# Low parts of the convolution and head weights: a negated copy by ScalarE and an accumulating DMA in place of a VectorE subtraction

## What was changed

For weight planes 0 and 1 of the first sweep's chunks 2 to 7, and for the eight halves of wv, wk, wq and wo, the subtraction on VectorE (on GpSimd for wo) goes. After the high part ScalarE makes a second copy of the raw value with scale -1 into the fp32r tile of the low part, which leaves minus the high part there, and a DMA on GpSimd's queue adds the raw value to that tile, from SBUF to SBUF. In the first sweep ScalarE does both for chunk c+1 before planes 3 and 2 of chunk c, and VectorE mixes x of chunk c+1 before the low parts of planes 3 and 2 of chunk c. TensorE and the next load of the staging buffer wait for the DMA (`added`). The high parts of wv move ahead of split_c(2) and those of wk ahead of evacuate(4).

```diff
+HEAD_WEIGHTS = ("wv", "wk", "wq", "wo")
+FIRST_ADDED = 2
+ADDED = [n for n, (kind, i) in enumerate(JOBS) if kind in HEAD_WEIGHTS or (kind == "kv" and i >= FIRST_ADDED)]
...
     def lo_parts(n):
 
+        return len(PIECES) - (n in ADDED) if n < CC else 1
+
+    def hi_parts(n):
+
         return len(PIECES) if n < CC else 1
...
+    def raw_part(n):
+
+        hi, lo = parts(n)
+        return (raw(n)[:, 1:3, :], lo[:, 0:2, :]) if n < CC else (raw(n), lo)
+
+    def wait_lo(eng, n):
+
+        if n in ADDED:
+            eng.wait_ge(added[n], 16)
+        if JOBS[n][0] not in HEAD_WEIGHTS:
+            eng.wait_ge(lo_done[n], lo_parts(n))
+
...
             elif before is not None:
-                sp.wait_ge(lo_done[before], lo_parts(before))
+                wait_lo(sp, before)
...
+        def add_raw(n):
+            pool.wait_ge(minus_hi, ADDED.index(n) + 1)
+            wait_loaded(pool, n)
+            src, dst = raw_part(n)
+            nc.gpsimd.dma_start(dst, src, accum_op=ALU.add).then_inc(added[n], 16)
+
...
-        pool.wait_ge(lo_done[JOB["wq", 1]], 1)
-        for i in range(2):
-            split_lo(JOB["wo", i])
+        for n in ADDED[0:CC - FIRST_ADDED]:
+            add_raw(n)
+        for n in ADDED[CC - FIRST_ADDED:]:
+            add_raw(n)
...
+        def write_minus_hi(n):
+            src, dst = raw_part(n)
+            copy(dst, src, -1.0).then_inc(minus_hi, 1)
...
+            if n in ADDED:
+                write_minus_hi(n)
...
-        for c in SPLIT:
-            split_x(c)
-            for i in range(len(PIECES)):
-                split_piece(c, i)
+        split_x(0)
+        split_piece(0, 0)
+        split_piece(0, 1)
+        split_piece(0, 2)
+        split_x(1)
+        split_piece(1, 0)
+        for c in range(1, CC):
+            if c >= 2:
+                split_x(c)
+            if c + 1 < CC:
+                split_piece(c + 1, 0)
+                write_minus_hi(c + 1)
+            split_piece(c, 1)
+            split_piece(c, 2)
...
         hi_q(7)
+        split_hi(JOB["wv", 0])
+        split_hi(JOB["wv", 1])
         split_c(2)
         split_c(3)
-        split_hi(JOB["wv", 0])
-        split_hi(JOB["wv", 1])
+        for n in range(JOB["wk", 0], JOB["wq", 0]):
+            split_hi(n)
         evacuate(4)
-        split_hi(JOB["wk", 0])
+        split_hi(JOB["wq", 0])
         evacuate(5)
-        split_hi(JOB["wk", 1])
+        split_hi(JOB["wq", 1])
         split_c(4)
         split_c(5)
-        for n in range(JOB["wq", 0], JOB["wo", 1] + 1):
+        for n in range(JOB["wo", 0], JOB["wo", 1] + 1):
             split_hi(n)
...
+        mix_x(2)
         for c in range(2, CC):
-            mix_x(c)
             mix_w(c)
-            split_chunk(c)
+            split_x(c)
+            if c + 1 < CC:
+                mix_x(c + 1)
+            split_piece(c, 1)
+            split_piece(c, 2)
         mix_w(JOB["q", 0])
...
-        split_lo(JOB["wv", 0])
-        split_lo(JOB["wv", 1])
         finish_conv(4)
-        split_lo(JOB["wk", 0])
         finish_conv(5)
-        split_lo(JOB["wk", 1])
         v_out(0)
         v_out(1)
         split_c(4)
         split_c(5)
-        for i in range(2):
-            split_lo(JOB["wq", i])
         v_out(2)
...
-                        pe.wait_ge(lo_done[n], i + 1)
+                        if i == 0 and n in ADDED:
+                            pe.wait_ge(added[n], 16)
+                        else:
+                            pe.wait_ge(lo_done[n], i + 1 - (n in ADDED))
                         for f in groups:
                             last = products(sweep, c, f, run, PASSES[2:3])
                 elif sweep == 0:
 
                     pe.wait_ge(x_lo, NTH[c] + 1)
-                    pe.wait_ge(lo_done[n], 1)
+                    pe.wait_ge(added[n], 16)
                     for f in groups[0:2]:
                         products(sweep, c, f, PLANE_ORDER[0:2])
```

More of the change, by code:

```diff
@@ L220, in emit @@
     hi_done = sem("weights_hi")
-    lo_done = [sem(f"{kind}{i}_lo") for kind, i in JOBS]
+    minus_hi = sem("weights_minus_hi")
+    added = {n: sem(f"{JOBS[n][0]}{JOBS[n][1]}_added") for n in ADDED}
+    lo_done = {n: sem(f"{JOBS[n][0]}{JOBS[n][1]}_lo") for n in range(len(JOBS)) if JOBS[n][0] not in HEAD_WEIGHTS}
     conv_used, acc_done = sem("conv_chunk_used"), sem("conv_acc_done")
@@ L305, in lo_parts, with raw_hi_count, mixed_hi_count @@
     def lo_parts(n):
+        return len(PIECES) - (n in ADDED) if n < CC else 1
+    def hi_parts(n):
         return len(PIECES) if n < CC else 1
     def split_count(n):
-        return sum(lo_parts(i) for i in range(n + 1) if not is_whole(i))
+        return sum(hi_parts(i) for i in range(n + 1) if not is_whole(i))
+    def raw_part(n):
[6 more added lines that the diff above has]
+            eng.wait_ge(lo_done[n], lo_parts(n))
+    def raw_hi_count(c):
+        return 3 * c + 1 if c < 2 else 3 * c - 1
+    def mixed_hi_count(c, i):
+        return 3 * c + i + 1 + (1 <= c < CC - 1)
     def pieces(n):
-        before = split_count(n - 1) if n else 0
-        return [(slice(run[0], run[-1] + 1), before + i + 1) for i, run in enumerate(PIECES)]
+        counts = [raw_hi_count(n)] + [mixed_hi_count(n, i) for i in (1, 2)]
+        return [(slice(run[0], run[-1] + 1), count) for run, count in zip(PIECES, counts)]
     def chunks_used(kind, c):
@@ L716, in split_chunk @@
         def split_chunk(c):
[L717 to L720, removed]
+            split_x(c)
+            for i in range(len(PIECES) - lo_parts(c), len(PIECES)):
+                split_piece(c, i)
         def lo_q(c):
@@ L1019, in wait_chunk @@
                 wait_x_split(pe, c)
-            n = JOB["q" if sweep else "kv", c]
-            pe.wait_ge(lo_done[n], lo_parts(n))
+            wait_lo(pe, JOB["q" if sweep else "kv", c])
         def convolve(sweep):
@@ L1153, in add_out @@
             if s % (HP // 2) == 0 and HI in rows:
-                pe.wait_ge(lo_done[JOB["wo", s // (HP // 2)]], 1)
+                wait_lo(pe, JOB["wo", s // (HP // 2)])
             for c in rows:
@@ L1222, in _ @@
         for kc in range(KC):
-            pe.wait_ge(lo_done[JOB["wv", kc]], 1)
+            wait_lo(pe, JOB["wv", kc])
         for g in range(4):
             project_v(g)
-        project_qk(0, (((lo_done[JOB["wk", 0]], 1), (lo_done[JOB["wk", 1]], 1), (v_ready, 2)),
-                       ((lo_done[JOB["wq", 0]], 1), (lo_done[JOB["wq", 1]], 1), (c_lo, 6), (v_ready, 3))))
+        project_qk(0, (((added[JOB["wk", 0]], 16), (added[JOB["wk", 1]], 16), (v_ready, 2)),
+                       ((added[JOB["wq", 0]], 16), (added[JOB["wq", 1]], 16), (c_lo, 6), (v_ready, 3))))
         project_v(4)
```

## What the kernel has to compute

```python
x = conv(inputs, conv_w, taps=3, padding="SAME") + conv_b
q, k, v = split(x, 3, axis=-1)
qh, kh, vh = einsum("btd,dhe->bthe", q, wq) + bq, ..., ...
p = softmax(where(causal, qh * scale @ kh, NEG_INF))
o = einsum("bhqk,bkhe->bqhe", p, vh)
o = einsum("bqhe,hed->bqd", o, wo) + bo
x = layernorm(inputs + o @ proj_w + proj_b)
x = layernorm(x + base(x) + SCALING * gated_experts(x))
```

## The kernel as it stood

| | before |
|---|---|
| time, median of 3 | 259.45 us (259.44 to 264.43) |
| profiled execution | 259.07 us, span of its slowest core 257.3 us |
| spans of the 8 cores | 252.9 to 257.3 us |
| busy: PE, DVE, ACT, POOL | 90%, 77%, 44%, 21% |
| chain that ended last, by engine | DVE 48%, PE 36%, issue 8%, ACT 4%, DMA 2% |

### One profiled run, no edit

How to read it: one execution, slowest core, us unless ns; L and a number is a source line. 1 busy time by engine, 2 the same in 40 slices (tenths; PEclk the granted TensorE clock), 3 DMA queues, 4 the chain that set the end, 5 groups by cost and what they waited for, 6 DMA issues and landing times.

```text
span 257.3 us, 4055 instructions; the slowest of 8 cores (252.9 to 257.3 us)
## 1 busy us (share of the span) xinstructions
PE 230.4 (90%) x1514; PEld 202.3 (79%) x1514; DVE 198.6 (77%) x473; ACT 114.4 (44%) x268; POOL 52.8 (21%) x36
## 2 busy tenths in 40 slices
PE   6699999996999995999999979879897999999990
PEld 5699888886999983778787857647685998989980
DVE  2899999999999989257877879947997858545444
ACT  3344444443534757178979887837110101011000
POOL 0020000000000000600433451662954040220000
PEclk9689999996899999799999999979999999999997
DMA  5986544325544691840221530616000002020022
GB/s 152 301 282 163 152 141 121 118 70 143 164 112 136 161 308 43 257 143 3 93 92 22 169 95 8 247 16 243 0 0 0 4 0 82 3 82 1 3 82 82
DMA packets 9379, 27.59 MB, mean 107 GB/s; under 512 B 1808, under 2 KB 1808, under 8 KB 9360
## 3 DMA queue, kind: packets, MB, share of 16 engines
q1 hardware_dynamic: 9360, 27.33, 34.9%
HBM read 25.23 MB, written 2.10 MB: 106 GB/s over the span
## 4 chain that ended last, share of the span: by engine, by line
DVE 48%; PE 36%; issue 8%; ACT 4%; DMA 2%; SPq 0%; POOL 0%; DVEq 0%; POOLq 0%; ACTq 0%
PE bank L1196 12%; DVE weight_stage L654 10%; PE bank L1108 8%; DVE conv_w_kv L654 8%; DVE x_planes L654 3%; DVE x_split L654 3%; DVE conv_w_q L654 3%; PE bank L1159 3%; PE bank L1122 3%; DMA weight_stage<-in_conv_w_kv 2%; DVE scores_and_probs L654 2%; PE bank L1096 2%; DVE scores_and_probs L752 2%; PE bank L1211 2%; PE bank L1011 2%
## 5 line engine op out<-in xcount | busy, mean ns | idle before, releaser
L1011 PE MATMUL bank<-x_split,conv_w_kv 128*128 128x256 f32 x384 | 55.2, 306 | 8.4 <-ACT conv_w_kv L462 5.2
L1011 PEld LDWEIGHTS bank<-x_split,conv_w_kv 128*128 128x128 f32 x384 | 52.4, 211 | 11.3 <-issue 9.3
L1196 PE MATMUL bank<-ffn_w,x_T 128*128 128x512 f32 (+4 forms) x288 | 53.4, 341 | 0.1
L1196 PEld LDWEIGHTS bank<-ffn_w,x_T 128*128 128x128 f32 x288 | 46.5, 188 | 4.3 <-DVE ffn_w L654 0.3
L654 DVE TENSOR_TENSOR weight_stage<-weight_stage 128x512 f32<-128x512 f32 (+1 forms) x48 | 26.5, 557 | 4.4 <-DMA weight_stage<-in_conv_w_kv 2.3
L536 ACT ACTIVATE scores_and_probs<-scores_and_probs,score_neg_max 128x128 f32<-128x128 f32 x64 | 24.8, 391 | 4.5 <-DVE score_neg_max L757 4.5
L1011 PE MATMUL bank<-x_split,conv_w_q 128*128 128x256 f32 x192 | 23.7, 284 | 0.6 <-DVE conv_w_q L654 0.3
L1011 PEld LDWEIGHTS bank<-x_split,conv_w_q 128*128 128x128 f32 x192 | 23.2, 192 | 1.0 <-DVE conv_w_q L654 0.5
L398 POOL TENSOR_TENSOR ffn_w<-weight_stage,ffn_w 128x1162 fp32r<-128x1162 f32 x6 | 17.5, 2919 | 30.4 <-ACT ffn_w L462 30.4
L462 ACT ACTIVATE x_split<-x_planes 128x1024 fp32r<-128x1024 f32 x8 | 8.5, 1060 | 30.0 <-DVE x_planes L654 30.0
L398 POOL TENSOR_TENSOR wo_split<-weight_stage,wo_split 128x1024 fp32r<-128x1024 f32 x2 | 4.7, 2367 | 82.9 <-DVE wq_split L654 82.9
(11 more groups left out here) (98 smaller groups left out, 376.5 us busy)
## 6 DMA issues: line engine op xcount, KB each, us to landing
weight_stage<-in_conv_w_kv SPq DMA_DIRECT2D x7, 768.0 KB, 5.8
weight_stage<-in_ffn_w SPq DMA_DIRECT2D x8, 581.0 KB, 3.8
weight_stage<-in_conv_w_q SPq DMA_DIRECT2D x8, 384.0 KB, 4.0
x_raw<-in_xT SPq DMA_DIRECT2D x8, 257.0 KB, 6.0
x_tile<-in_x SPq DMA_DIRECT2D x4, 512.0 KB, 5.5
out<-residual_sum SPq DMA_DIRECT2D x8, 256.0 KB, 2.2
weight_stage<-in_wv SPq DMA_DIRECT2D x2, 512.0 KB, 3.9
weight_stage<-in_wk SPq DMA_DIRECT2D x2, 512.0 KB, 3.6
```

What stands on the lines that cost most here:

```text
L1011: last = nc.tensor.matmul(banks[ACC[e][pl // 2]][:, pl % 2 * UQ:(pl % 2 + 1) * UQ], w[:, a, pl, f * P:(f + 1) * P], xs[:, c, b, pl, :], st ...
L1196: mm = nc.tensor.matmul(ps_f[b % 2][n][:, 0:z0 - a0], x1T[:, b % 2, a, kc, :], wf[kc][c][:, a0:z0], start=(kc == 0 and i == 0), stop=(n == ...
```

## Expected

The prediction took VectorE to bound the kernel in the first sweep. It summed 5.4 + 0.5 + 1.5 - 0.5 = 6.9 us, taking 259.45 to 252.5 us, with a range of 247.5 to 259.5 us.

## On the chip

Slower: a run takes 3.1% more time than it did.

The changed kernel takes 267.97 us (median of 4) against 259.6 us for the kernel before on the same chip. The ratio is 1.0313 with a 95% interval of 1.028 to 1.0347. One of the four executions took 274.06 us, with two cores at a granted clock of 0.85, and the interval leaves it out.

The account below looks back on a forecast made before the run.

Parts of the forecast that it names:

- VectorE bounds the first sweep, and a subtraction less a chunk shortens it: First sweep, chunks 2 to 7: VectorE's period falls from 6.88 to about 5.8 us; 0.9 us a chunk taken, 5.4 us.
- 0.5 us for the last: Chunk 7 of the first sweep: TensorE's wait on the low parts of those planes goes too, 0.5 us more.
- the 0.119 forecast: First sweep: TensorE at full clock takes 0.119 us a matmul, 5.7 us for a chunk's 48.
- the 0.9 us a chunk that was taken: First sweep, chunks 2 to 7: gain per chunk from one 128x1024 subtraction less on VectorE, 5.4 us for six.
- the 5.9 us forecast: First sweep: 5.4 us for six chunks and 0.5 us for chunk 7, passed on by the second sweep.
- The second sweep passes the gain on: Second sweep: stays full of matmuls, so the first sweep's gain carries through it.
- The heads gain 1.5 us, less 0.5 us for ScalarE's copies: Heads: wq and wk subtractions leave VectorE, 1.5 us gained; ScalarE's copies in front of TensorE's work give 0.5 us back.
- The two terms that it did price: Heads: 1.5 us gained from the wq and wk subtractions leaving VectorE, and 0.5 us back for ScalarE's extra copies.
- the forecast gain of 1 us: Heads: 1.5 us gained from subtractions leaving VectorE, less 0.5 us for ScalarE's copies.
- The strongest way to the other side: First sweep: addition and load over 7 us a chunk delay ScalarE, about 263 us; slower by over 2% had chance 0.14.

## Afterwards

### Why the prediction was wrong

The forecast was 252.5 us; the kernel took 268.0 us, outside the range and on the other side. The main cause is that the DMA additions into the head weights wv, wk and wq land 10 to 14 us after they are issued, at a place where TensorE needs the result at once: with those eight DMAs left out, and all else kept, the kernel took 255.76 us against 260.39 us before, and with the additions in the heads alone, the first sweep as it was, 273.11 us against 260.39 us.

- **VectorE bounds the first sweep, and a subtraction less a chunk shortens it: right, but mis-sized.** The forecast took 5.4 us for six chunks and 0.5 us for the last. With only the sweep changed the kernel took 256.75 us against 260.39 us, a gain of 3.6 us. In the whole change TensorE then ran at its own pace (169 matmuls in 20.0 us at full clock, 0.118 us each, close to the 0.119 forecast), which makes 5.7 us a chunk where it had been 6.88: more than the 0.9 us a chunk that was taken. The missing part lies at chunk 2: its addition was the first, took 10.2 us to land beside the first weight and x loads, and TensorE stood 3.9 us for it, after which the granted clock was 0.78 over the next 10 us. On the eight cores of that execution this wait was 2.1 to 4.1 us. With the head additions left out, the five cores that stood at most 2.6 us for it ended their second sweep 5.2 to 6.5 us earlier than the same cores before, about the 5.9 us forecast, and the three that stood 2.9 to 4.0 us ended it 3.4 to 4.7 us earlier.
- **The second sweep passes the gain on: right.** It ended at 88.8 us, 4.2 us earlier than before.
- **The heads gain 1.5 us, less 0.5 us for ScalarE's copies: this step failed.** It priced what left VectorE and what came to ScalarE, and left the DMA in between at nothing. That DMA cost 13.0 us: with it the kernel was 8.4 us slower than before, and without it 4.6 us faster. In the sweep the addition is issued a chunk before it is needed. In the heads the negated copy of wv's second half ended at about 86.4 us and TensorE wanted it at 88.8; it landed at 97.9. The wq additions, issued at 94.1 and 96.6 us, landed 13.8 us later, where a subtraction of the same 128x1024 took VectorE 1.2 us. TensorE stood 9.2 us and then 3.2 us. The two terms that it did price came out mis-sized as well. With the head additions left out the whole wait at q went (2.44 us), but ScalarE's copies, in front of work that TensorE wants, made it stand 3.1 us at k and not 0.5: 2.6 us back and not 0.5. From the first v to the first q projection it then took 10.6 to 11.5 us, and 10.2 before. The total was 255.76 us, with the head part as before 256.75 us, a difference inside the intervals, so the forecast gain of 1 us is not shown.
- **The strongest way to the other side was the DMA, but it was put in the wrong stage.** The forecast was about 263 us if addition and load together took over 7 us a chunk of the first sweep. The weight loads there did slow, from 5.8 to 7.6 us, an addition took 7.2 us, and ScalarE once stood 3.9 us for a load. But behind chunk 2 the chunk of lead took it up: 272 matmuls ran without a gap. The time came out above 263 us, but not by this path. The heads, where 4.2 MB of additions meet 2.6 MB of loads (wq, wo and the projection bias), were not priced, though the two wq subtractions of 2.36 us had been named as what q waits behind: whatever replaces them has to land in that time.
- **The clock made it worse.** The granted clock fell to 0.50 (1.2 GHz) within the 9.2 us in which TensorE stood idle, and it was still there when the v projection began. Its 24 matmuls took 7.89 us at 0.70 on average, where they take 5.63 us at 1.00. That is 2.3 us of the loss, and it follows from the wait. The Trainium skill, "TensorE: Matmul & The Clock Gate", section "HAM oscillation — how this bites in real kernels", describes a kernel in which TensorE waits for a DMA between short bursts of matmuls, and each next burst starts at the lowered clock. The trace here agrees for its one wait of 9.2 us, behind which the matmuls began at 0.50.

Two things make the additions late, and taking away either one brings back only part of the wait for wv. Adding holds the DMA engines twice as long as copying: eight plain copies in place of the eight additions took 2.6 us a MB of engine time against 5.1, the kernel 260.54 us, and TensorE still waited 6.0 us for wv. And loads share those engines: with wq, wo and the bias held back the first four additions landed in 6.3 to 7.0 us instead of 10.4 to 13.1 us, and TensorE still waited 5.0 us. What share of the remaining 6 to 7 us is the queueing of one addition behind another was not separated; the issues were 1.9 to 3.0 us apart, and 512 KB at the 195 GB/s measured is 2.7 us, so they did overlap.

### What to carry to other kernels

Work that moves from an engine to a DMA turns from a duration into a latency, and it pays only where the result is wanted a good deal later: here about 7 us, and up to 14 us beside loads, for 512 KB that VectorE subtracts in 1.2 us. Price such a DMA at every place where it is put, and with it the copies that prepare it: the same edit gained 3.6 us where it ran a chunk ahead and lost 12.7 us where the result was wanted at once. Count an accumulating transfer as twice its bytes against the DMA's capacity (5.1 against 2.6 us of engine time a MB here), and add the buffers that it now holds back: the wo loads waited for wv's additions too, and were issued at 95.3 us and not at 90.5.

### What the runs showed of the hardware

- An accumulating DMA within SBUF ran at 194 to 196 GB/s with the 16 engines full, loads from HBM at 399 GB/s in the same run, and plain copies within SBUF beside loads at 332 GB/s in another.
- One addition of 512 KB took 6.3 us to land at the least in the heads, with others in flight and no load from HBM beside it. The Trainium skill, "DMA: Bandwidth & Descriptors", section "Anatomy of one DMA — SWDGE (gpsimd) path", gives 2.0 us plus the bytes at 436 GB/s, an estimate of 3.2 us for 512 KB. No plain copy within SBUF ran alone here; beside loads the fastest took 5.0 us. The loads of wv, 512 KB each from HBM on SyncE's queue, landed in 3.2 us (median) in the kernel after.
- GpSimd was busy 0.86 us at an accumulating issue of the heads and 0.53 to 0.56 us at a plain one; in the whole change each of the eight came behind a copy of ScalarE for which GpSimd had stood idle (1.0 us and more).
- The granted clock of TensorE went from 1.00 to 0.50 while it stood idle for 9.2 us, and back to 1.00 while it ran the 24 matmuls behind.
